# First attention: its moves with one run per partition, and the next pair's weights and bias tables issued by ACT in a queue of its own

## The chip, the cores and the metric

The kernel runs on one core of a Trainium2 chip. The metric is the device time of one execution in microseconds (us), as the median of several runs. The kernel before took 1401.15 us (three runs, 1399.33 to 1402.80).

The core has five engines with instruction streams of their own, and they meet through semaphores. TensorE (PE) does matmuls; its weight loads are shown as PEld. VectorE is DVE, ScalarE is ACT, GpSimd is POOL, and SyncE is SP, which here issues the DMAs. In the profile, SPq is the queue of SP in which DMAs are issued.

## What is computed

The program is a chain of four layers on a token matrix x of 2 x 1024 tokens with 128 features, each of the form x = x + layer(layernorm(x)): an attention with a relative position bias, a mixture of eight experts, a second attention of another kind, and a feed-forward layer. The change is in the first attention alone:

```
q, k, v = x @ Wq, x @ Wkv          # 16 heads of 64 features
dots = q @ k.T / 8 + bias          # bias[h, i, j] depends on j - i alone
out = softmax(dots) @ v            # per head and batch
x = x + out.reshape(...) @ Wo + bo
```

Everything is in 32-bit floating point.

## The kernel before, in words

The function bias_attention holds the first attention. The 16 heads are worked on in 8 pairs, and for each pair the two batches are two units, so there are 16 units (u). A unit has 8 steps (m counts them over all units, 128 in all); a step treats 128 queries of both heads of the pair against all 1024 keys.

What one step does:

- TensorE multiplies queries and keys into the PSUM tensor scores (qk, L275), for both heads.
- VectorE adds the bias and finds the negated row maximum (bias_max, L385), one instruction per head. The bias of a head comes from a table in SBUF (bias_table), in which partition p holds the bias row shifted by p, so that a slice of it is the bias of a tile of queries.
- ACT takes the exponential with the row sum (exponent, L443), and VectorE inverts the sum (invert_sum, L389).
- POOL scales the rows by the inverse (L435).
- The probabilities have to be turned, so that keys lie along the partitions. For one of the four (step, head) tiles in each group of two steps TensorE turns them (turn_probs, L326) into the PSUM tensor turned, and ACT copies them to probsT (copy_turned, L450). For the other three, VectorE transposes blocks of 32 x 32 into the tensor flat (turn_flat, L395), which leaves each block in the right form but in the wrong quarter of the partitions; 16 DMAs per group then move blocks between the four quarters of 32 partitions, from flat to probsT (move, L250). Each of them moves three rows of 256 numbers for each of 32 partitions.
- TensorE multiplies the turned probabilities with v (pv, L341) four steps later, 16 matmuls of 256 columns per step.

Beside this, in the first steps of a unit TensorE makes the queries, keys and values of the next unit (project, L297, and project_v, L305), which ACT copies out of PSUM (copy_projection, L466 and L472). In the last two steps of a unit it multiplies the finished output of an earlier unit by Wo (project_out, L318), and VectorE adds that to x (add_out, L403). Every fourth step ACT copies half a unit's output out of out_ps (store_half, L459).

What sets the order: each engine's program is written out by hand in order of m. TensorE does turn_probs(m), the projection, qk(m + 2) and pv for step m - 4. VectorE does bias_max(m + 2) for both heads, the reciprocals and the transposes of step m + 1. ACT does copy_turned(m), copy_projection and the exponentials of step m + 2. scores has a single buffer, so qk(m) waits for bias_max(m - 1). The tensor flat has two buffers, so a transpose for group G waits until the move of group G - 2 has landed (semaphore moved); probsT has three.

All DMAs are issued by SP. Its program first loads the weights and tables of pairs 0 and 1 (load, L240 and L242: three weight tiles of 64 KB and two tables of 960 KB) together with some smaller tensors. Then it does move(G) for G = 0 to 63, and after the move of the first group of pairs 1 to 6 it waits until the additions of the pair before are done and loads the tables and weights of the next pair, into the buffers of that pair's parity:

```
for G in range(GROUPS):
    move(G)
    pair, part = divmod(G, BATCH * TILE_STEPS // PER_GROUP)
    if part == 0 and 0 < pair < L0_PAIRS - 1:
        sp.wait_ge(biased, 2 * TILE_STEPS * BATCH * pair)
        load(pair + 1)
```

Of the kernel before, what the change touches and what calls it, by code (L numbers as in the profile page):

```python
# [4 lines left out]
FP32 = mybir.dt.float32  # L5
# [6 lines left out]
P = 128  # L12
# [167 lines left out]
def bias_attention(nc, S, Wq, Wkv, Wo, bo, gate_w):  # L180
# [26 lines left out]
    with ExitStack() as held:  # L207
# [6 lines left out]
        neg_max = held.enter_context(nc.sbuf_tensor("neg_max", [P, RING, 2], FP32))  # L214
        sums = held.enter_context(nc.sbuf_tensor("row_sums", [P, RING, 2], FP32))
        inv = held.enter_context(nc.sbuf_tensor("row_inv", [P, RING, 2], FP32))
        flat = held.enter_context(nc.sbuf_tensor("flat", [P, FLAT_RING, FLAT_ROWS, QUADS, PER_QUAD], FP32))
        probsT = held.enter_context(nc.sbuf_tensor("probsT", [P, GROUP_RING, 2 * PER_GROUP, QUADS, PER_QUAD], FP32))
        OT = held.enter_context(nc.sbuf_tensor("OT", [P, BATCH, SEQ], FP32))
        wo = held.enter_context(nc.sbuf_tensor("wo", [P, L0_PAIRS, DIM], FP32))  # L220
        bo_rows = held.enter_context(nc.sbuf_tensor("bo_rows", [P, DIM], FP32))
# [6 lines left out]
            turned[:, n * BANK:(n + 1) * BANK] for n in range(V_PARTS)]  # L228
        def product(u, n):
            return FIRST[n] if u == 0 else proj[:, :]  # L230
        def pv_steps(m):
            lag = m - PV_LAG
            return (lag // PER_GROUP, lag % PER_GROUP) if 0 <= lag < STEPS else None
        @block.sync
        def _(sp):
            def load(pair):
                parity = pair % 2
                for n, src in enumerate((Wq[:, pair * P:(pair + 1) * P], Wkv[:, pair * P:(pair + 1) * P],
                                         Wkv[:, L0_HEADS * DH + pair * P:L0_HEADS * DH + (pair + 1) * P])):
                    sp.dma_start(W[:, parity, n, :], src).then_inc(weights_in[parity], 16)  # L240
                for h in range(2):
                    sp.dma_start(table[:, parity, h, :],  # L242
                                 toeplitz_rows(S.bias_vec, 2 * pair + h)).then_inc(tables_in[parity], 16)
            def move(G):
                sp.wait_ge(flat_turned, FLAT_ROWS * (G + 1))
                if G >= GROUP_RING:
                    sp.wait_ge(pv_done, G - GROUP_RING + 1)
                for src in range(QUADS):
                    for dst in range(QUADS):
                        sp.dma_start(probsT[dst * BLOCK:(dst + 1) * BLOCK, G % GROUP_RING, 1:4, src, :],  # L250
                                     flat[src * BLOCK:(src + 1) * BLOCK, G % FLAT_RING, :, dst, :]).then_inc(moved[G % 2], 16)
            load(0)
            sp.dma_start(bo_rows[:, :], bo.partition_broadcast(P)).then_inc(bo_in, 16)
            sp.dma_start(wo[:, :, :], Wo.rearrange("(a p) n -> p a n", p=P)).then_inc(S.wo_in, 16)
            load(1)
            sp.dma_start(S.gateT[:, :], gate_w.rearrange("e d -> d e"),
                         allow_slow_non_contiguous=True).then_inc(S.gate_in, 16)
            for G in range(GROUPS):
                move(G)
                pair, part = divmod(G, BATCH * TILE_STEPS // PER_GROUP)  # L260
                if part == 0 and 0 < pair < L0_PAIRS - 1:
                    sp.wait_ge(biased, 2 * TILE_STEPS * BATCH * pair)
                    load(pair + 1)
        @block.tensor
        def _(pe):
            def qk(m):
# [62 lines left out]
            def pv(G, part):  # L329
                u = G * PER_GROUP // TILE_STEPS  # L330
                b, slot = u % BATCH, G % GROUP_RING
                if part == 0:
                    pe.wait_ge(turned_copied, G + 1)
                    pe.wait_ge(moved[G % 2], 256 * (G // 2 + 1))
                    pe.wait_ge(proj_copied, COPIES * (u + 1))
                    if G % 2 == 0 and G >= 2:
                        pe.wait_ge(half_stored, G // 2)
                cols = slice((G % 2) * GQ, (G % 2 + 1) * GQ)
                for kb in range(KB // 2 * part, KB // 2 * (part + 1)):
                    for h in range(2):  # L340
                        last = pe.matmul(out_ps[h * DH:(h + 1) * DH, cols], v[:, b, kb, h * DH:(h + 1) * DH],  # L341
                                         probsT[:, slot, 2 * h:2 * h + 2, :, kb * BLOCK:(kb + 1) * BLOCK],
                                         start=kb == 0, stop=kb == KB - 1)
                if part == 1:
                    last.then_inc(pv_done, 1)
# [25 lines left out]
        @block.vector  # L371
        def _(dve):
            def bias_max(m, h):
                u, t = divmod(m, TILE_STEPS)
                parity = (u // BATCH) % 2
                if t == 0 and u % BATCH == 0:
                    dve.wait_ge(tables_in[parity], 32 * (u // 4 + 1))
                dve.wait_ge(scores_ready, m + 1)
                if m >= RING:
                    if (m - RING) % PER_GROUP == 0 and h == 0:  # L380
                        dve.wait_ge(probs_turned, (m - RING) // PER_GROUP + 1)
                    else:
                        dve.wait_ge(flat_turned, flat_rows(m - RING, h))
                dve.nop(nofuse=True)
                dve.tensor_tensor_reduce(probs[:, m % RING, h, :], scores[:, h, :], table[:, parity, h, t * P:t * P + SEQ],  # L385
                                         -1.0, 3e38, ALU.add, ALU.min, neg_max[:, m % RING, h:h + 1]).then_inc(biased, 1)
            def invert_sum(m, h):
                dve.wait_ge(exp_done, 2 * m + h + 1)
                dve.reciprocal(inv[:, m % RING, h:h + 1], sums[:, m % RING, h:h + 1]).then_inc(sums_inverted, 1)  # L389
            def turn_flat(m, h):  # L390
                G, s = divmod(m, PER_GROUP)
                dve.wait_ge(probs_scaled, 2 * m + h + 1)
                if s == 0 and G >= FLAT_RING:
                    dve.wait_ge(moved[G % 2], 256 * (G // 2))
                dve.transpose(flat[:, G % FLAT_RING, 2 * h + s - 1, :, :].rearrange("p q (k j) -> p q k j", j=BLOCK),  # L395
                              probs[:, m % RING, h, :].rearrange("p (k q j) -> p q k j", q=QUADS, j=BLOCK)).then_inc(flat_turned, 1)
            def add_out(u, part):
                if u == 0 and part == 0:
                    dve.wait_ge(bo_added, 1)
                dve.wait_ge(out_projected, OUT_PARTS * u + part + 1)  # L400
                tile = (u % BATCH) * TPB + 4 * part
                rows = S.X[:, tile:tile + 4, :].rearrange("p a b -> p (a b)")
                dve.tensor_tensor(rows, rows, proj[:, :], ALU.add).then_inc(out_added, 1)  # L403
            for m in range(LOOK):
                for h in range(2):
                    bias_max(m, h)
                for h in range(2):
                    invert_sum(m, h)
            turn_flat(0, 1)
            for m in range(STEPS):  # L410
                u, t = divmod(m, TILE_STEPS)
                if m + LOOK < STEPS:
                    bias_max(m + LOOK, 0)
                    bias_max(m + LOOK, 1)
                    invert_sum(m + LOOK, 0)
                if (m + 1) % PER_GROUP == 1:
                    turn_flat(m + 1, 0)
                if m + LOOK < STEPS:
                    invert_sum(m + LOOK, 1)
                if m + 1 < STEPS:  # L420
                    turn_flat(m + 1, 1)
                ahead, at = divmod(m + 1, TILE_STEPS)
                if at >= COPIES and 1 <= ahead < UNITS:
                    add_out(ahead - 1, at - COPIES)
            for part in range(OUT_PARTS):
                add_out(UNITS - 1, part)
# [11 lines left out]
        def _(act):  # L438
# [6 lines left out]
            def copy_turned(m):  # L445
                G, s = divmod(m, PER_GROUP)
                act.wait_ge(probs_turned, G + 1)
                if G >= GROUP_RING:
                    act.wait_ge(pv_done, G - GROUP_RING + 1)
                act.activation(probsT[:, G % GROUP_RING, s, :, :].rearrange("p q (k j) -> p k q j", j=BLOCK),  # L450
                               turned[:, :].rearrange("p (k q j) -> p k q j", q=QUADS, j=BLOCK),
                               ACT.Copy).then_inc(turned_copied, 1)
            def store_half(n):
# [25 lines left out]
            for m in range(STEPS):  # L479
                u, t = divmod(m, TILE_STEPS)  # L480
                if m % PER_GROUP == 0:
                    copy_turned(m)
                if t < COPIES and u + 1 < UNITS:
                    copy_projection(u + 1, t)
                if m + LOOK < STEPS:
# [1367 lines left out]
```

## Time and profile before

| | |
|---|---|
| median of three runs | 1401.15 us |
| the profiled execution | 1405.52 us |
| its span, first to last instruction | 1403.6 us |
| TensorE busy | 1222.0 us (87%) |
| VectorE busy | 975.3 us (69%) |
| ACT busy | 650.0 us (46%) |
| POOL busy | 591.4 us (42%) |
| granted TensorE clock, mean of the span | 0.910 |
| DMA packets of SP's queue | 139042, 128.60 MB, 35.6% of 16 engines |

The span begins with the first instruction and ends with the last; the execution's time holds some 2 us more. Busy time is the time in which an engine worked on instructions; waiting and the issuing of DMAs don't count. The granted clock is the share of full speed that TensorE was given: 1.0 is 2.4 GHz, and 0.5 is 1.2 GHz; a value between them is a mean over a stretch that has both. The first attention lies between about 20 and 772 us of the span.

### The profile page before, as it was taken

What the parts mean: (1) busy time and instruction counts of PE and PEld (TensorE: products, weight loads), DVE (VectorE), ACT (ScalarE), POOL (GpSimd) and SP (SyncE); (2) the same over time, 40 slices, a digit from 0 to 9 for tenths busy, and PEclk for the clock granted to TensorE, in tenths of its full rate; (3) what the DMA queues carried; (4) which work ended last, traced back from release to release, by engine and by line L of the source; (5) the groups of instructions that cost most, each with busy time, mean ns of one, the idle gap of its engine ahead of it and who ended that gap; (6) DMA issues with size and microseconds to landing.
All of it is one profiled execution on the core that took longest, in us unless ns stands there. A gap on an engine that the chain in (4) does not pass through costs nothing. (4 is left out here: it accounts for less than half of the span.)

```text
span 1403.6 us, 20925 instructions
## 1 busy us (share of the span) xinstructions
PE 1222.0 (87%) x7037; PEld 734.9 (52%) x7037; DVE 975.3 (69%) x2159; ACT 650.0 (46%) x1290; POOL 591.4 (42%) x344
## 2 busy tenths in 40 slices
PE   5899899998998989999986799996799987966565
PEld 2345555454554545545544566663477666845444
DVE  4788688787887878878882544446577787173796
ACT  2666466564655656656651222222577771012221
POOL 1776567675766666766671000000133332010143
PEclk9999999999999999999998699997899996576597
DMA  5355756657557575575554000000000001010000
GB/s 171 98 145 145 196 147 180 162 143 195 149 148 194 144 195 147 144 194 148 146 145 109 23 24 12 22 12 24 9 1 2 3 1 46 19 27 1 0 8 22
DMA packets 139143, 129.87 MB, mean 93 GB/s; under 512 B 22556, under 2 KB 136160, under 8 KB 138992
## 3 DMA queue, kind: packets, MB, share of 16 engines
q1 hardware_dynamic: 139042, 128.60, 35.6%
q8 instruction: 54, 0.88, 0.3%
q14 instruction: 47, 0.39, 0.1%
HBM read 26.64 MB, written 1.23 MB: 20 GB/s over the span
## 5 line engine op out<-in xcount | busy, mean ns | idle before, releaser
L435 POOL TENSOR_TENSOR probs<-probs,row_inv 128x1024 f32<-128x1024 f32 x256 | 479.2, 1893 | 229.4 <-DVE row_inv L389 229.4
L443 ACT ACTIVATE probs<-probs,neg_max 128x1024 f32<-128x1024 f32 x256 | 293.6, 1148 | 286.3 <-DVE neg_max L385 286.3
L385 DVE CUSTOM_DVE_ANT_0 probs<-scores,bias_table 128x1024 f32<-128x1024 f32 x256 | 301.1, 1211 | 30.4 <-PE scores L275 29.3
L341 PE MATMUL out_ps<-probsT,v 128*64 128x256 f32 x2048 | 260.9, 399 | 32.9 <-issue 26.9
L275 PE MATMUL scores<-kT,qT 64*128 64x512 f32 x1024 | 256.0, 618 | 14.9 <-DVE neg_max L385 14.5
L395 DVE STREAM_TRANSPOSE flat<-probs 128x1024 f32<-128x1024 f32 x192 | 234.0, 1231 | 44.3 <-DMA probsT<-flat 44.0
L341 PEld LDWEIGHTS out_ps<-probsT,v 128*64 128x64 f32 x2048 | 143.4, 141 | 185.6 <-issue 107.0
L275 PEld LDWEIGHTS scores<-kT,qT 64*128 64x128 f32 x1024 | 88.7, 187 | 133.0 <-issue 72.2
L548 PE MATMUL hidden_ps<-XT,w 128*128 128x512 f32 x256 | 118.2, 605 | 0.7 <-DVE hidden L618 0.7
L721 POOL TENSOR_TENSOR l_probs_n<-l_probs,l_inv 128x1024 f32<-128x1024 f32 x32 | 60.5, 1892 | 112.4 <-DVE l_inv L847 112.4
L1068 POOL MEMSET XLT<- 128x64 f32 x4 | 0.4, 151 | 233.8 <-POOLq L115 233.8
L389 DVE RECIPROCAL row_inv<-row_sums 128x1 f32<-128x1 f32 x256 | 39.3, 153 | 84.7 <-ACT probs L443 84.7
L580 ACT ACTIVATE silu<-hidden_ps 128x512 f32<-128x512 f32 x64 | 38.2, 597 | 128.9 <-PE hidden_ps L548 128.9
L618 DVE TENSOR_TENSOR hidden<-silu,hidden_ps 128x512 f32<-128x512 f32 x64 | 44.0, 687 | 68.5 <-ACT silu L580 68.4
L548 PEld LDWEIGHTS hidden_ps<-XT,w 128*128 128x128 f32 x256 | 47.2, 195 | 48.6 <-issue 47.1
L326 PE MATMUL turned<-ident,probs 128*128 128x128 f32 x512 | 70.0, 280 | 0.6 <-POOL probs L435 0.6
L558 PEld LDWEIGHTS y_ps<-w2s,hidden 128*128 128x128 f32 x512 | 60.7, 192 | 18.6 <-DVE hidden L618 18.1
L326 PEld LDWEIGHTS turned<-ident,probs 128*128 128x128 f32 x512 | 55.0, 141 | 27.0 <-issue 22.1
L1724 POOL TENSOR_TENSOR f_rounded_y<-f_rounded_y,f_magic 128x704 f32<-128x704 f32 (+1 forms) x12 | 18.5, 1540 | 115.8 <-DVE f_rounded_y L1496 115.8
L297 PE MATMUL proj<-XT,w_qkv 128*128 128x512 f32 x120 | 64.5, 619 | 1.4 <-ACT qT L466 0.7
L450 ACT ACTIVATE probsT<-turned 128x1024 f32<-128x1024 f32 x64 | 64.4, 1007 | 0.0
L558 PE MATMUL y_ps<-w2s,hidden 128*128 128x128 f32 x512 | 62.5, 275 | 1.4 <-DVE hidden L618 1.4
(267 smaller groups left out, 1615.1 us busy)
## 6 DMA issues: line engine op xcount, KB each, us to landing
probsT<-flat SPq DMA_DIRECT2D x1024, 96.0 KB, 2.2
bias_table<-bias_vec SPq DMA_DIRECT2D x16, 960.0 KB, 7.3
w<-in_L_ffn_w SPq DMA_DIRECT2D x16, 128.0 KB, 2.1
X<-in_L_attn_x SPq DMA_DIRECT2D x2, 512.0 KB, 5.0
w_qkv<-in_L_attn_Wkv SPq DMA_DIRECT2D x16, 64.0 KB, 2.0
w2s<-in_L_ffn_w SPq DMA_DIRECT2D x8, 128.0 KB, 2.3
slot_rows<-rank_dram SPq DMA_DIRECT2D x2, 512.0 KB
out<-X SPq DMA_DIRECT2D x4, 256.0 KB, 2.3
```

Source lines behind the costliest of these rows:

```text
L275: last = pe.matmul(scores[:, h, half * BANK:(half + 1) * BANK], qT[h * DH:(h + 1) * DH, b, t * P:(t + 1) * P], kT[h * DH:(h + 1) * DH, b, ...
L297: pe.matmul(product(u, n), W[:, parity, which, :], tokens, start=True, stop=True).then_inc(projected, 1)
L326: last = pe.transpose(turned[:, kb * P:(kb + 1) * P], probs[:, m % RING, 0, kb * P:(kb + 1) * P], S.ident[:, :])
L341: last = pe.matmul(out_ps[h * DH:(h + 1) * DH, cols], v[:, b, kb, h * DH:(h + 1) * DH], probsT[:, slot, 2 * h:2 * h + 2, :, kb * BLOCK:(kb ...
L385: dve.tensor_tensor_reduce(probs[:, m % RING, h, :], scores[:, h, :], table[:, parity, h, t * P:t * P + SEQ], -1.0, 3e38, ALU.add, ALU.min ...
L395: dve.transpose(flat[:, G % FLAT_RING, 2 * h + s - 1, :, :].rearrange("p q (k j) -> p q k j", j=BLOCK), probs[:, m % RING, h, :].rearrange ...
L435: pool.tensor_tensor(probs[:, m % RING, h, :], probs[:, m % RING, h, :], inv[:, m % RING, h:h + 1].broadcast_to([P, SEQ]), ALU.mult).then_ ...
L443: act.activation(probs[:, m % RING, h, :], probs[:, m % RING, h, :], ACT.Exp, bias=neg_max[:, m % RING, h:h + 1], scale=-1.0, accum_out=su ...
L450: act.activation(probsT[:, G % GROUP_RING, s, :, :].rearrange("p q (k j) -> p k q j", j=BLOCK), turned[:, :].rearrange("p (k q j) -> p k q ...
L548: last = pe.matmul(hidden_ps[:, half, n, :], w13[:, parity, n, half * P:(half + 1) * P], S.XT[:, c * BANK:(c + 1) * BANK], start=True, sto ...
L558: last = pe.matmul(y_ps[:, j % 2, t * P:(t + 1) * P], hidden[:, j % 2, half, t * P:(t + 1) * P], w2s[:, parity, half, :], start=half == 0, ...
L721: pool.tensor_tensor(probs_n[:, s % RING, :, :, :].rearrange("p h t k -> p (h t) k"), probs[:, s % RING, :, :, :].rearrange("p h t k -> p ...
```

## The change

The tensors flat and probsT get their dimensions in another order: the quarter of the partitions comes ahead of the row. For one pair of source and destination quarters, the three rows of a partition then lie one behind the other on both sides, and each DMA of a move has one run of 768 numbers (3072 bytes) per partition where it had three of 256. The transposes of VectorE, the copy of ACT and the PV matmul of TensorE address the new order; they handle the same elements in the same order as before.

The function load moves out of SP's program and takes the issuing queue as an argument. The loads of pairs 0 and 1 stay with SP. Those of pairs 2 to 7 are issued by ACT, at steps 16, 32, ... 96, after copy_turned and before copy_projection, with the wait that SP had. They go into ACT's own DMA queue, where nothing else is issued.

```
-        flat = ...("flat", [P, FLAT_RING, FLAT_ROWS, QUADS, PER_QUAD], FP32))
-        probsT = ...("probsT", [P, GROUP_RING, 2 * PER_GROUP, QUADS, PER_QUAD], FP32))
+        flat = ...("flat", [P, FLAT_RING, QUADS, FLAT_ROWS, PER_QUAD], FP32))
+        probsT = ...("probsT", [P, GROUP_RING, QUADS, 2 * PER_GROUP, PER_QUAD], FP32))
...
+        def load(queue, pair):
+            parity = pair % 2
+            for n, src in enumerate((Wq[:, pair * P:(pair + 1) * P], Wkv[:, pair * P:(pair + 1) * P],
+                                     Wkv[:, L0_HEADS * DH + pair * P:L0_HEADS * DH + (pair + 1) * P])):
+                queue.dma_start(W[:, parity, n, :], src).then_inc(weights_in[parity], 16)
+            for h in range(2):
+                queue.dma_start(table[:, parity, h, :],
+                             toeplitz_rows(S.bias_vec, 2 * pair + h)).then_inc(tables_in[parity], 16)
...
-                        sp.dma_start(probsT[dst * BLOCK:(dst + 1) * BLOCK, G % GROUP_RING, 1:4, src, :],
-                                     flat[src * BLOCK:(src + 1) * BLOCK, G % FLAT_RING, :, dst, :]).then_inc(moved[G % 2], 16)
-            load(0)
+                        sp.dma_start(probsT[dst * BLOCK:(dst + 1) * BLOCK, G % GROUP_RING, src, 1:4, :],
+                                     flat[src * BLOCK:(src + 1) * BLOCK, G % FLAT_RING, dst, :, :]).then_inc(moved[G % 2], 16)
+            load(sp, 0)
...
             for G in range(GROUPS):
                 move(G)
-                pair, part = divmod(G, BATCH * TILE_STEPS // PER_GROUP)
-                if part == 0 and 0 < pair < L0_PAIRS - 1:
-                    sp.wait_ge(biased, 2 * TILE_STEPS * BATCH * pair)
-                    load(pair + 1)
...
-                                         probsT[:, slot, 2 * h:2 * h + 2, :, kb * BLOCK:(kb + 1) * BLOCK],
+                                         probsT[:, slot, :, 2 * h:2 * h + 2, kb * BLOCK:(kb + 1) * BLOCK].rearrange("p q s j -> p s q j"),
...
-                dve.transpose(flat[:, G % FLAT_RING, 2 * h + s - 1, :, :].rearrange("p q (k j) -> p q k j", j=BLOCK),
+                dve.transpose(flat[:, G % FLAT_RING, :, 2 * h + s - 1, :].rearrange("p q (k j) -> p q k j", j=BLOCK),
...
-                act.activation(probsT[:, G % GROUP_RING, s, :, :].rearrange("p q (k j) -> p k q j", j=BLOCK),
+                act.activation(probsT[:, G % GROUP_RING, :, s, :].rearrange("p q (k j) -> p k q j", j=BLOCK),
...
                 if m % PER_GROUP == 0:
                     copy_turned(m)
+                pair, step = divmod(m, TILE_STEPS * BATCH)
+                if step == 0 and 0 < pair < L0_PAIRS - 1:
+                    act.wait_ge(biased, 2 * TILE_STEPS * BATCH * pair)
+                    load(act, pair + 1)
                 if t < COPIES and u + 1 < UNITS:
                     copy_projection(u + 1, t)
```

## Rows read from the trace of the kernel before

**Rows 1.** Timeline of VectorE: start us, us, engine, line; two unit starts.

```profile
435.19 1.21 DVE L385 CUSTOM_DVE_ANT_0 probs<-scores,bias_table 128x1024 f32<-128x1024 f32 x1
...
477.47 1.23 DVE L385 CUSTOM_DVE_ANT_0 probs<-scores,bias_table 128x1024 f32<-128x1024 f32 x1
```

**Rows 2.** Busy time by stretch: us, then PE, PEld, DVE, ACT, POOL, clock, DMA.

```profile
116.00:165.00 49.00, 43.97 (x272) 23.50 (x270) 36.11 (x64) 26.60 (x44) 30.75 (x17) 0.97 0.71 181
165.00:208.00 43.00, 43.00 (x258) 22.83 (x257) 35.51 (x62) 26.60 (x44) 28.99 (x16) 0.96 0.59 147
208.00:254.00 46.00, 43.61 (x276) 23.35 (x276) 35.40 (x63) 26.60 (x44) 30.91 (x17) 1.00 0.70 183
...
297.00:345.00 48.00, 43.56 (x272) 23.06 (x270) 35.37 (x63) 26.60 (x44) 30.45 (x17) 0.97 0.69 180
...
387.00:435.00 48.00, 43.74 (x278) 23.43 (x276) 35.48 (x62) 26.61 (x44) 30.85 (x17) 1.00 0.70 180
435.00:477.00 42.00, 42.00 (x254) 22.32 (x250) 35.43 (x63) 26.59 (x44) 28.58 (x16) 0.96 0.60 150
477.00:525.00 48.00, 44.37 (x276) 23.70 (x276) 36.25 (x64) 26.60 (x44) 31.33 (x17) 0.98 0.70 181
...
567.00:614.00 47.00, 43.75 (x273) 23.22 (x273) 35.72 (x63) 26.60 (x44) 31.18 (x17) 0.98 0.70 181
```

**Rows 3.** Waits of VectorE and SP's queue: us in total, times, longest.

```profile
DVE flat L395 <- DMA probsT<-flat: 44.0, 25, 6.1
...
SPq L250 <- DVE flat L395: 20.8, 5, 19.7
```

**Rows 4.** SP's queue: moves (ns min/median/max), their landing, and timeline from 289 us.

```profile
L250 SPq DMA_DIRECT2D probsT<-flat x1024: 585/599/2130, 49.2 to 760.2; - x171
...
DMA to landing us min/median/max: 2.1/2.2/7.8
...
289.46 36.08 SPq L250 DMA_DIRECT2D probsT<-flat  x54
...
328.50 88.08 SPq L250 DMA_DIRECT2D probsT<-flat  x128
```

**Rows 5.** Timeline of VectorE: the transposes of group 25, and two groups later.

```profile
321.87 1.22 DVE L395 STREAM_TRANSPOSE flat<-probs 128x1024 f32<-128x1024 f32 x1
...
343.22 1.25 DVE L395 STREAM_TRANSPOSE flat<-probs 128x1024 f32<-128x1024 f32 x1 [6.07 <-DMA probsT<-flat]
```

**Rows 6.** Busy time by stretch (columns as rows 2), at a boundary.

```profile
328.00:331.00 3.00, 3.00 (x26) 2.03 (x24) 2.84 (x7) 1.88 (x5) 1.51 (x1) 1.00 0.98 322
...
342.00:346.00 4.00, 2.79 (x14) 1.85 (x16) 2.78 (x3) 0.00 (x0) 0.00 (x0) 0.57 0.63 159
```

**Rows 7.** Other issues by SP: ns min/median/max, first and last start us.

```profile
L77 SPq DMA_DIRECT2D emb<-in_L_attn_rel_emb x1: 423/423/423, 3.4 to 3.4; - x1
...
L242 SPq DMA_DIRECT2D bias_table<-bias_vec x16: 432/432/1292, 21.0 to 597.9; - x16
L79 SPq DMA_DIRECT2D bias_vec<-bias_row x1: 308/308/308, 16.3 to 16.3; - x1
```

**Rows 8.** Timeline of the attention's end: VectorE, SP's queue, TensorE.

```profile
743.64 2.35 DVE L395 STREAM_TRANSPOSE flat<-probs 128x1024 f32<-128x1024 f32 x2
...
739.61 21.22 SPq L250 DMA_DIRECT2D probsT<-flat  x33
...
762.50 5.25 PE L341 MATMUL out_ps<-probsT,v 128*64 128x256 f32 x32 [5.02 <-issue]
```

**Rows 9.** Timeline of ACT and TensorE at the same place of a short unit.

```profile
396.55 1.01 ACT L450 ACTIVATE probsT<-turned 128x1024 f32<-128x1024 f32 x1
...
397.45 0.60 ACT L466 ACTIVATE qT<-proj 128x512 f32<-128x512 f32 x1
...
398.87 1.15 ACT L443 ACTIVATE probs<-probs,neg_max 128x1024 f32<-128x1024 f32 x1 [0.82 <-DVE neg_max L385]
399.22 0.30 PEld L297 LDWEIGHTS proj<-XT,w_qkv 128*128 128x128 f32 x2 [0.39 <-issue]
```

More of the change, by code:

```diff
@@ L216, in bias_attention @@
         inv = held.enter_context(nc.sbuf_tensor("row_inv", [P, RING, 2], FP32))
-        flat = held.enter_context(nc.sbuf_tensor("flat", [P, FLAT_RING, FLAT_ROWS, QUADS, PER_QUAD], FP32))
-        probsT = held.enter_context(nc.sbuf_tensor("probsT", [P, GROUP_RING, 2 * PER_GROUP, QUADS, PER_QUAD], FP32))
+        flat = held.enter_context(nc.sbuf_tensor("flat", [P, FLAT_RING, QUADS, FLAT_ROWS, PER_QUAD], FP32))
+        probsT = held.enter_context(nc.sbuf_tensor("probsT", [P, GROUP_RING, QUADS, 2 * PER_GROUP, PER_QUAD], FP32))
         OT = held.enter_context(nc.sbuf_tensor("OT", [P, BATCH, SEQ], FP32))
@@ L235, in _ @@
         def _(sp):
[L236 to L243, printed above, removed]
             def move(G):
@@ L249, in move @@
                     for dst in range(QUADS):
-                        sp.dma_start(probsT[dst * BLOCK:(dst + 1) * BLOCK, G % GROUP_RING, 1:4, src, :],
-                                     flat[src * BLOCK:(src + 1) * BLOCK, G % FLAT_RING, :, dst, :]).then_inc(moved[G % 2], 16)
-            load(0)
+                        sp.dma_start(probsT[dst * BLOCK:(dst + 1) * BLOCK, G % GROUP_RING, src, 1:4, :],
+                                     flat[src * BLOCK:(src + 1) * BLOCK, G % FLAT_RING, dst, :, :]).then_inc(moved[G % 2], 16)
+            load(sp, 0)
             sp.dma_start(bo_rows[:, :], bo.partition_broadcast(P)).then_inc(bo_in, 16)
             sp.dma_start(wo[:, :, :], Wo.rearrange("(a p) n -> p a n", p=P)).then_inc(S.wo_in, 16)
-            load(1)
+            load(sp, 1)
             sp.dma_start(S.gateT[:, :], gate_w.rearrange("e d -> d e"),
```

## The prediction

> **What bounds the kernel now.** I read the time by stretches first. The first attention fills the span from about 33 us to 768 us, and its 128 steps come in 16 units of 8. One unit, measured from the start of one bias addition (L385) to the eighth after it, takes 42.3 us when nothing holds it: 435.19 to 477.47 [rows 1]. Every second unit takes longer, though. The windows of the units in which SP loads the next pair's tables and weights last 49, 46, 48, 48, 48 and 47 us, and the others 42 to 43 [rows 2]. The engines' work is the same in both: ACT 26.6 us, POOL 17 or 16 instructions, VectorE about 35.5 us. What the reader should see is TensorE: in the short units it is busy for the whole window (42.00 of 42.00), in the long ones for about 43.7 of 48. So the short units are bound by TensorE and the long ones by a wait.
>
> The list of waits says whose: VectorE's 32x32 transposes (L395) waited 44.0 us in 25 places for a move to land, up to 6.1 us [rows 3]. The queue that issues the moves, SP, waited for its input in only 5 places of 64, 20.8 us, of which 19.7 is the first [rows 3]. SP is thus issuing all the time from 49 us to 761 us. A group of two steps needs 16 move issues; their median is 599 ns [rows 4], and with the gap between them 54 take 36.08 us, or 0.668 each, 128 take 88.08 us, or 0.688 each [rows 4]. That is 10.7 to 11.0 us for a group, where the TensorE-bound unit gives 42.3 / 4 = 10.6. **SP is slower than TensorE**, falls a little further behind with every group, and every eighth group adds a load: from 289.46 + 36.08 = 325.54 to 328.50, 3.0 us in which no move is issued [rows 4].
>
> One boundary in detail: the last transpose of group 25 ends at 321.87 + 1.22 = 323.09 us; SP is still issuing the move of group 24 until 325.54, then the load, and starts group 25 at 328.50, 5.4 us late [rows 4, 5]. Two groups later VectorE wants that half of flat back and stands 6.07 us [rows 5]. TensorE runs dry behind it, and from 342 to 346 us its granted clock is 0.57, a stretch partly at the lower level of 1.2 GHz [rows 6]. Stall and slow clock together make 48 us of 42.
>
> **The change part by part.**
>
> *Layout of flat and probsT.* Each move still carries 96 KB, but as one run of 3 x 256 numbers per partition, 3072 bytes, in 32 runs instead of 96 of 1024 bytes. There are still 1024 moves. What an issue of this shape takes no row shows. Below: 0.31 us, the 16-run store of the bias row; above: 0.60, no change [rows 4, 7]. The nearest row is the load of emb, also 32 runs in 32 partitions: 423 ns; tables of 128 runs take 432 [rows 7]. I take 0.43, with the gap of 0.05 between issues 0.48, or 7.7 us per group against TensorE's 10.6. Even at an unchanged 0.60 a group without disturbed issues is 16 x 0.64 = 10.2.
>
> *The consumers of the new layout.* The PV matmul, ACT's copy and VectorE's transpose handle as many elements as before, still in runs of at least 32. The matmul walks the same eight runs of 32, only their two strides change places. ACT's copy in runs of 32 takes 1.01 us, less than the exponential over straight rows with 1.15 [rows 9], so I see no price for runs and set all three at zero. The transposes lose their straight 1024-element row for four of 256; were each 0.1 us slower, a step would have 0.15 us more VectorE work, which lies under TensorE in most steps.
>
> *SP loses six loads.* 6 x 3.0 = 18 us of issue time, and the 2 MB of each load no longer stand ahead of the next group's moves. Together with the first part this makes SP's queue short enough in every unit. Then all units should go at TensorE's pace: the six long ones last 286 us together [rows 2] and would last 6 x 42.3 = 253.8, a gain of 32.2. Of the short units some are nearer 43 us (165 to 208 [rows 2]); for three of them with small waits I add an estimated 0.7 or so each, 2.3 together. **Term one: 34.5 us**, which includes the slow-clock stretches after the stalls. It can't be more, as TensorE is full in the short units; if the moves stay slow, it is less (first rival).
>
> *The tail.* The last transposes end at 745.99, but SP issues until 760.83, and the last group's PV starts at 762.50 [rows 8]. With SP on time these 16 issues begin at once: now they begin at 760.83 - 16 x 0.64 = 750.6, so 4.6 us are won, and at 0.48 instead of 0.64 each another 2.6. **Term two: 6 us** (4.6 to 7.2).
>
> *ACT takes over the six loads.* At step 16, 32, ... ACT issues five DMAs behind its copy of turned and ahead of its copy of the projection. Its wait on biased is met already: two exponentials of a later step stand ahead of it in the program. Behind the issues stand the projection copy (TensorE's next projection waits for it) and the exponentials (VectorE's reciprocals and, through POOL, TensorE wait for those). In the same place of an undisturbed unit the copy of turned runs from 396.55, the projection copy from 397.45, and the exponential starts at 398.87 after 0.82 us of idleness; TensorE's next projection starts at 399.22 [rows 9]. Five issues at 0.48 are 2.4 us. If the queue gets to them early, while ACT stands idle before its exponentials, the cost is 0. If they start with the copy of turned, the projection copy runs 398.95 to 399.55 and the exponential is 0.7 late; if they start only when that copy has ended, 1.7 late. No ACT issue stands in this trace, so 0 to 1.7 is a bound from SP's durations. Nothing catches up behind it, TensorE being full. I take 1.2 each. **Term three: minus 7 us** (0 to 10).
>
> *The table transfer.* While the tables come in, the DMA engines are 0.98 busy [rows 6] and the group's moves behind them land after up to 7.8 us instead of 2.2 [rows 4]. From then on both streams share the engines. The move of such a group may still end 3 us late; but started on time, at 323.1 in the example, it may take until the stand at 337.15 (343.22 - 6.07), 14 us for a move of 7.7 + 2. I set this at zero; cover gone, it is the second rival.
>
> Sum: 34.5 + 6 - 7 = 33.5 us. The profiled execution took 1405.5 us (span 1403.6); the median of the runs is 1401.15, 4.4 less. From the median: **1401.2 - 33.5, about 1367 us**. Its own range is all costs at their good end, 34.5 + 7.2 = 41.7, and 2 us of scatter, or 1357, up to 1374.
>
> **The rivals.**
>
> *The moves stay as slow as they are (12%).* If 3072-byte runs are issued no faster, and the long issues (up to 2130 ns [rows 4]) stay, a group costs 10.7 to 11.0, and SP is the bound still: 64 x (0.1 to 0.4) = 8 to 28 us of term one are lost. Time 1375 to 1396. For it: the trace has no other row of a move between two SBUF tensors. Against: emb's 423 ns.
>
> *The tables hold the moves up as before (5%).* The engines carry the same bytes, so the stall of about 5.3 us stays at each of six boundaries: the 32 us remain and the tail pays for ACT, some 1401. The Trainium skill, DMA: Bandwidth & Descriptors, section Issuing engines are not separate DMA queues, speaks for it: DMAs of any issuer run on the same 16 engines and interleave, and another issuer saves only the sequencer's time, usually small beside the transfer. Here the trace says it is not small: SP's issue time is what the units wait for. Against the rival: the 128 issues that begin beside the tables average 0.688 us, the 54 without tables 0.668 [rows 4], 2.6 us in all, while SP's lateness of 5.4 us goes.
>
> *ACT's issues take turns with SP's (10%).* SP's moves are in full flow when ACT loads. If every ACT issue first waits for a move's, five cost 5 x (0.60 + 0.43) = 5.2 us; the exponential is then 3.4 to 4.4 us late, 6 x that is 20 to 27 us, and the time is 1401 - 40.5 + 20 to 27, or 1381 to 1388. A page has this as a rule: the Trainium skill, Perfetto Trace Analysis, section DMA Instruction — HWDGE (DVE, Sync), has one descriptor generator shared by two sequencers, locked for each DMA. No row here can show it, as only SP issues.
>
> *Slower: ACT's queue is held for whole moves (5%).* ACT gets its turn only when SP pauses. A load would then hold the projection copy and the exponentials for most of a group's issue time. It decides from 40.5 / 6 = 6.8 us per load on; at 10 us each the time is 1401 - 40.5 + 60 = 1421. Against it: nothing in the trace orders the two queues so.
>
> **How the numbers follow.** The forecast keeps 68%. Around no change, 0.3% or 4.2 us is what a measurement of this kernel can tell. Faster by more: the forecast, the shared turns and nearly all of the slow moves, 0.90. Within it: the tables' case, 0.05. Slower: 0.05. The range from 1356 to 1389 takes in the forecast's own, the shared turns and half of the slow moves, and leaves out the rest.
>
> **What would show it.** Right: the move's median issue near 0.43, SP waiting for the transposes in most groups, VectorE's 44.0 us wait for moves below 5, all units at 42 to 43 us, no half-clock stretch between 160 and 740. The idle time before the exponentials at each load says what ACT's issues cost. Wrong would be a move issue of 0.6 with the wait still there (first rival), landings above 7 us with a stall (second), or ACT issues of 1 us and more (third, fourth).

## The result, and the profile after

The changed kernel takes 1392.5 us (median of seven runs, 1385.5 to 1395.1) against 1401.2 us (seven runs by now, with the same median): ratio 0.993, 95% interval 0.990 to 0.996. That is faster, but by 9 us where 34 were forecast, and above the range, which ended at 1389. The profiled execution is the fastest of the seven (1385.5 us, span 1383.8), while that of before was near the slowest of its runs; the two traces differ by 20 us, twice what the medians do, and the rows below have to be read with that in mind. Of the 20 us, 16 lie ahead of the last waiting PV matmuls (they start at 746.35 instead of 762.50 [rows 8]), and 4 in later stages, which the change doesn't touch. Of the 16, 2.5 stand ahead of the first move (46.6 instead of 49.2 us), where nothing changed either.

Waits of VectorE for moves, the queue of SP by line, and the DMA queues, all of the kernel after:

```profile
DVE flat L391 <- DMA probsT<-flat: 27.1, 8, 6.4
```

```profile
L250 SPq DMA_DIRECT2D probsT<-flat x1024: 507/592/1942, 46.6 to 744.1; - x171
...
DMA to landing us min/median/max: 2.0/2.1/8.5
```

```profile
q1 hardware_dynamic: 69186, 115.63, 33.3%
q10 hardware_dynamic: 4320, 12.98, 3.1%
```

The 25 waits of 44.0 us [rows 3] have become 8 of 27.1 us, but the longest is as long as before. A move's issue takes 592 ns instead of 599 [rows 4]; I had forecast 430. The packets of SP's queue have halved (139042 before), and yet the two queues together use 36.4% of the engines' time, before it was 35.6%.

Busy time by stretch, columns as in [rows 2]; first units with a load and without, then four stretches of 4 us at the first load:

```profile
113.00:158.00 45.00, 41.96 (x264) 22.37 (x260) 35.27 (x63) 26.71 (x44) 29.51 (x17) 1.00 0.75 194
158.00:201.00 43.00, 43.00 (x272) 22.77 (x272) 36.38 (x64) 26.60 (x44) 30.69 (x17) 1.00 0.61 148
201.00:247.00 46.00, 43.16 (x262) 22.85 (x258) 35.04 (x62) 26.71 (x44) 29.18 (x17) 0.96 0.72 185
...
290.00:334.00 44.00, 41.90 (x264) 22.21 (x260) 35.21 (x62) 26.71 (x44) 29.45 (x17) 1.00 0.72 192
...
376.00:422.00 46.00, 42.80 (x268) 22.74 (x268) 36.06 (x63) 26.71 (x44) 30.35 (x17) 1.00 0.71 187
...
464.00:513.00 49.00, 44.19 (x268) 23.45 (x268) 35.98 (x63) 26.71 (x44) 30.18 (x17) 0.97 0.69 178
...
555.00:601.00 46.00, 43.99 (x266) 23.03 (x264) 35.80 (x63) 26.72 (x44) 29.98 (x17) 0.96 0.70 184
```

```profile
120.00:124.00 4.00, 4.00 (x22) 1.82 (x22) 2.79 (x6) 3.87 (x7) 2.71 (x2) 1.00 0.79 204
124.00:128.00 4.00, 4.00 (x22) 1.56 (x18) 3.84 (x8) 3.14 (x6) 2.67 (x2) 1.00 1.04 318
128.00:132.00 4.00, 4.00 (x30) 2.25 (x28) 3.04 (x6) 2.23 (x4) 2.81 (x3) 1.00 0.99 290
132.00:136.00 4.00, 1.92 (x9) 0.62 (x8) 0.16 (x1) 1.55 (x4) 3.04 (x2) 1.00 1.03 254
```

The six loaded units now last 276 us together (45, 46, 44, 46, 49, 46) where they lasted 286. From 124 to 136 us the DMA engines are full. Counted by queue, the tables of ACT's queue take 0.92 of the engines from 124 to 128 us and the moves of SP's 0.09, then 0.71 and 0.32, and from 132 to 136 us the moves that have piled up take them alone. In these last 4 us VectorE works for 0.16 us and TensorE for 1.92. So there is still one stall per load, but its cause is another: before, SP started the group behind the load 3.9 to 6.6 us late; now the late group is the one whose moves are being issued when the tables come, two groups earlier than before. The timelines of ACT, and of VectorE, at this load:

```profile
120.92 1.14 ACT L439 ACTIVATE probs<-probs,neg_max 128x1024 f32<-128x1024 f32 x1
121.01 0.40 ACTq L235 DMA_DIRECT2D w_qkv<-in_L_attn_Wq  x1
121.44 0.94 ACTq L235 DMA_DIRECT2D w_qkv<-in_L_attn_Wkv  x2
...
122.41 0.58 ACTq L237 DMA_DIRECT2D bias_table<-bias_vec  x1
122.54 1.01 ACT L446 ACTIVATE probsT<-turned 128x1024 f32<-128x1024 f32 x1
123.02 0.61 ACTq L237 DMA_DIRECT2D bias_table<-bias_vec  x1
123.68 0.60 ACT L462 ACTIVATE qT<-proj 128x512 f32<-128x512 f32 x1
```

```profile
136.40 1.25 DVE L391 STREAM_TRANSPOSE flat<-probs 128x1024 f32<-128x1024 f32 x1 [4.05 <-DMA probsT<-flat]
```

ACT's queue issues the five DMAs from 121.01 on, while ACT still computes the exponential and the copies that stand ahead of them in its program; the projection copy starts 0.13 us after the copy of turned ends. At the other five loads it waits 0.2 to 0.6 us for the issues, 2.1 us in all. Their cost to ACT is nothing that matters.

### The profile page after: what moved, and what is told of

It reads as the page before. It is cut to its first block and busy times, and to the rows that moved or that the text cites. A ratio compares the mean times of both kernels' runs of the same rounds, so it can differ in the third digit from the quotient of the medians.

```text
span 1383.8 us, 20925 instructions
## 1 busy us (share of the span) xinstructions
PE 1209.6 (87%) x7037; PEld 725.7 (52%) x7037; DVE 975.0 (70%) x2159; ACT 650.9 (47%) x1290; POOL 592.5 (43%) x344
## 5 line engine op out<-in xcount | busy, mean ns | idle before, releaser
L337 PE MATMUL out_ps<-probsT,v 128*64 128x256 f32 x2048 | 256.0, 393 | 28.0 <-issue 21.1
L391 DVE STREAM_TRANSPOSE flat<-probs 128x1024 f32<-128x1024 f32 x192 | 234.0, 1231 | 27.2 <-DMA probsT<-flat 27.1
L446 ACT ACTIVATE probsT<-turned 128x1024 f32<-128x1024 f32 x64 | 64.4, 1007 | 0.0
```

Source lines behind the costliest of these rows:

```text
L391: dve.transpose(flat[:, G % FLAT_RING, :, 2 * h + s - 1, :].rearrange("p q (k j) -> p q k j", j=BLOCK), probs[:, m % RING, h, :].rearrange ...
L446: act.activation(probsT[:, G % GROUP_RING, :, s, :].rearrange("p q (k j) -> p k q j", j=BLOCK), turned[:, :].rearrange("p (k q j) -> p k q ...
```

## Experiments

The kernel before, measured beside each set of experiments, took 1402 to 1407 us; between sets, ratios compare better than times.

The first four ask where the 9 us come from and where the rest stayed. Theory A was mine after the two traces: the layout does nothing, the loads do it all.

**The layout alone.** The loads go back into SP's program:

```
             for G in range(GROUPS):
                 move(G)
+                pair, part = divmod(G, BATCH * TILE_STEPS // PER_GROUP)
+                if part == 0 and 0 < pair < L0_PAIRS - 1:
+                    sp.wait_ge(biased, 2 * TILE_STEPS * BATCH * pair)
+                    load(sp, pair + 1)
...
-                    load(act, pair + 1)
```

> The changed kernel's layout (one run of 3072 bytes per partition and move), with all loads still issued by SP between moves. Theory A, the loads are what counts: the changed kernel's gain comes from SP's freed issue time alone, since a move issue there still takes 592 ns and a 3072-byte packet (196 ns) takes as long as three of 1024 (3 x 65); this kernel is then the kernel before, ratio 1.00 within 0.003, VectorE waits about 44 us for moves. Theory B, the shape counts: fewer packets carry the gain; ratio about 0.993, the wait for moves near 27 us.

Measured: 1392.8 us, ratio 0.9936 (0.9915 to 0.9956), VectorE's wait 30.6 us in 14 places. **Theory A fell**, and theory B's numbers came, though nothing here shows its reason, fewer packets. The timeline of SP's queue in this kernel gives seven stretches of moves between the loads:

```profile
46.52 95.64 SPq L250 DMA_DIRECT2D probsT<-flat  x144
...
144.79 86.19 SPq L250 DMA_DIRECT2D probsT<-flat  x128
...
233.63 85.45 SPq L250 DMA_DIRECT2D probsT<-flat  x128
...
322.02 86.76 SPq L250 DMA_DIRECT2D probsT<-flat  x128
...
411.43 85.47 SPq L250 DMA_DIRECT2D probsT<-flat  x128
...
499.54 85.83 SPq L250 DMA_DIRECT2D probsT<-flat  x128
...
588.02 159.21 SPq L250 DMA_DIRECT2D probsT<-flat  x240
```

They sum to 684.6 us. In the kernel before, the same seven sum to 695.0; the fourth of them is in [rows 4], 88.08 against 86.76 here. So 1024 issues cost 10.5 us less, 10 ns each: the median accounts for 7, the issues above 0.7 us (42 before, 44 here) for 1. Since SP's queue has no slack, 10 ns per issue can be worth the 9 us of run time; that they are is inferred from the sizes, and from what the extra issue below costs.

**ACT's loads alone,** in the layout of before (the declarations of flat and probsT and the five places that address them, as in the diff above, taken back).

> The layout of before (three runs of 1024 bytes), with the later loads issued by ACT. Theory A: the whole gain, ratio about 0.993, VectorE waits 25 to 30 us for moves in the six units with a load, the other units at 42.2 to 42.3 us. Theory B: ratio 1.00 within 0.003, a wait near 44 us.

Measured: 1400.1 us, ratio 0.9974 (0.9963 to 0.9984), VectorE's wait 33.6 us in 15 places. SP is rid of 18 us of load issues, and 3 us of it arrive. From its first move to its last SP takes 707.4 us instead of 711.7: it now waits for VectorE in 10 places instead of 5, while VectorE waits for moves that come in beside the tables. The two parts of the change give 0.6% and 0.3%, together 0.7%.

**No later loads.** The loads of pairs 2 to 7 are left out:

```
-                if step == 0 and 0 < pair < L0_PAIRS - 1:
-                    act.wait_ge(biased, 2 * TILE_STEPS * BATCH * pair)
-                    load(act, pair + 1)
...
-                    pe.wait_ge(weights_in[parity], 48 * (u // 4 + 1))
+                    pe.wait_ge(weights_in[parity], 48)
```

> The changed kernel without the loads of weights and tables for pairs 2 to 7 (pairs 2 to 7 use the data of pairs 0 and 1, so that part of the computation differs): what the loads cost in all. Theory A: every unit takes 42.2 us, no wait for moves except at the very end, and the time falls by the six stalls and their half-clock stretches, about 24 us below the changed kernel: 1366 to 1372, ratio 0.976 to 0.98. Theory C, SP's issuing at 10.1 to 11.3 us per group is a bound by itself: stalls appear without loads too, once SP has fallen two groups behind, and the time stays above 1380.

Measured: 1375.1 us, ratio 0.979 (0.977 to 0.981). The loads cost the changed kernel some 17 us by times (1392.5 less 1375.1) and 19 by ratios; but the time did not get down to the 1366 to 1372 of theory A, nor stay above the 1380 of theory C. Theory C's mechanism is there all the same: VectorE waits 18.9 us for moves in 35 places, none longer than 1.6 us, and SP starts its groups 2 to 4 us late nearly everywhere.

**The tables in pieces,** 8 for the two tables of a pair (PIECES = 8), one per step.

```
+                if step < PIECES and 0 < pair < L0_PAIRS - 1:
+                    if step == 0:
+                        act.wait_ge(biased, 2 * TILE_STEPS * BATCH * pair)
+                        load_weights(act, pair + 1)
+                    load_piece(act, pair + 1, step)
```

> The changed kernel with the same bytes of tables, but each pair's two tables cut into 8 pieces of 480 columns (245 KB), of which ACT issues one per step over 8 steps; the weights go whole at the first of them. Theory A, the stall is the group of moves that shares the DMA engines with 2 MB at once: each piece delays a move by under 1 us, the six stalls go, 1366 to 1375, near the kernel without late loads. Theory D, the bytes or ACT's issuing cost the same wherever they stand: no better than the changed kernel, 1388 or more.

Measured: 1377.3 us, ratio 0.981 (0.979 to 0.983): as good as no loads at all, within the intervals, with all the bytes loaded; 2 us above theory A's range, and 11 below theory D's. It is not the bytes that cost, nor ACT's issuing, but that 2 MB come at once in the middle of a group's moves.

The next four ask what exactly is late, and what an issue costs.

**A third buffer of flat.** Ring and semaphores moved go from 2 to 3.

```
-    PER_GROUP, GROUP_RING, FLAT_RING = 2, 3, 2
+    PER_GROUP, GROUP_RING, FLAT_RING = 2, 3, 3
...
-                    dve.wait_ge(moved[G % 2], 256 * (G // 2))
+                    dve.wait_ge(moved[G % FLAT_RING], 256 * (G // FLAT_RING))
```

> The changed kernel with three buffers of flat instead of two, so that VectorE needs the move of group G - 3 and not of G - 2. Theory E, two causes in one place: a load makes the group under way land 5 to 8 us after its last issue instead of 1.5, and VectorE has less slack than that. A third buffer adds 10.6 us of slack: no stall at the loads, VectorE's wait for moves under 5 us, time 1364 to 1374. Theory F, TensorE's PV matmuls, which need the same moves four steps later, would then stall in VectorE's place: waits for moves move to L337 and the time stays above 1380.

Measured: 1396.2 us, ratio 0.993 (0.991 to 0.995): nothing won against the changed kernel. VectorE never waits for a move now, as theory E said, but theory F is right: TensorE stands instead, in its timeline at the first load:

```profile
131.79 1.99 PE L271 MATMUL scores<-kT,qT 64*128 64x512 f32 x8
138.35 3.52 PE L337 MATMUL out_ps<-probsT,v 128*64 128x256 f32 x16 [4.58 <-issue]
141.80 1.20 PE L293 MATMUL proj<-XT,w_qkv 128*128 128x512 f32 x2
```

The PV matmuls of step 2G + 4 need the same late move at about the same time: it lands at 138.26 us, and they start at 138.35. The 16 of them then take 3.52 us instead of 1.95: from 138 to 142 us the granted clock is 0.57, partly at the lower level, where it was 1.00 before the idle stretch.

**Four of 16 moves issued by ACT.**

```
+                if m % PER_GROUP == 1:
+                    move(act, m // PER_GROUP, range(3, QUADS))
```

> The changed kernel with 12 of a group's 16 moves issued by SP and 4 by ACT, behind its exponentials of the odd step. Theory E, issue time of SP's queue is the bound: SP needs 7.9 us for a group instead of 10.6, ACT's issues run while ACT computes, and the last moves of a loaded group are issued 2.7 us earlier, so that the stalls shrink to 1 to 3 us each and the end of the stage comes 2 us earlier: 1362 to 1378. Theory G, the issues of both queues take turns at one generator: SP's issues grow from 592 ns towards 750 or more while ACT issues, nothing is won, 1388 or more.

Measured: 1387.6 us, ratio 0.987 (0.983 to 0.991), between the two theories. SP starts every group on time, and its median issue stays at 594 ns beside ACT's 614 (the two lines below), so theory G's turns don't occur. But ACT's own queue pays, as its timeline shows:

```profile
L248 SPq DMA_DIRECT2D probsT<-flat x768: 507/594/2380, 47.0 to 746.4; - x192
L248 ACTq DMA_DIRECT2D probsT<-flat x256: 514/614/2037, 49.3 to 740.7; - x128
```

```profile
172.83 1.26 ACTq L248 DMA_DIRECT2D probsT<-flat  x2
174.19 0.60 ACT L455 ACTIVATE OT<-out_ps 128x512 f32<-128x512 f32 x1 [1.37 <-issue]
```

Four issues last longer than the exponential that covers them, and the copies behind them start 1.37 us late. Units without a load last 43.5 to 44.9 us here, where they lasted 42.2.

This run also shows what it was not made for: VectorE waits for no move at all, although the tables are whole. ACT reaches the load later, as its timeline shows:

```profile
130.40 1.02 ACTq L237 DMA_DIRECT2D bias_table<-bias_vec  x2
```

By 130.6 us SP has issued the last of its moves of the group whose transposes ended at 123.0. In the changed kernel the tables were issued at 122.41 us, while SP issued the group of that time until 131.3. So a whole load holds up the moves that are issued behind it. A load placed between two groups' moves, with nothing else changed, was not tried.

**One more issue per group,** a copy from XT to a spare tile, which the kernel doesn't use:

```
+                if G > 0:
+                    sp.wait_ge(spare_in, 16 * G)
+                sp.dma_start(spare[:, :], S.XT[0:BLOCK, 0:FLAT_ROWS * PER_QUAD]).then_inc(spare_in, 16)
```

> The changed kernel with a 17th DMA of the same shape per group, from XT to a spare tile that nobody reads: the suspected cost, doubled in a small dose. Theory E: SP's queue needs 0.64 us more for each of 64 groups, 41 us in all, and since a group of SP (10.6 us) is as long as a group of TensorE (10.55) most of it comes through: 25 to 41 us over the changed kernel, 1417 to 1434. Theory H, not issue time but the landing or the bytes hold VectorE: 1/16 more bytes, under 10 us, below 1402.

Measured: 1424.0 us, ratio 1.012 (1.006 to 1.018); over the changed kernel that is 31.5 us by times and some 26 by ratios (0.993), for 41 us of added issue time. Theory E. The wait in the edit is for the copy of the group before, which has long landed: SP goes on 0.04 us after its last move. So SP's queue has no slack against TensorE. What it costs as it is, only taking issues away can show (twelve moves, below).

**A probe of the issue itself,** 25 DMAs ahead of the first move:

```
+            shapes = (("sb32", 32, 768, False), ("sb128", 128, 768, False), ("hbm32", 32, 768, True), ("sb32s", 32, 64, False), ("sb64", 64, 768, False))
...
+                    src = Wkv[0:parts, 0:wide] if hbm else S.XT[0:parts, 0:wide]
+                    sp.dma_start(spare[n][0:parts, 0:wide], src).then_inc(spare_in, 16)
```

> The changed kernel with 25 DMAs into spare tiles ahead of the first move, five of each shape: 32 partitions x 3072 bytes from SBUF, 128 x 3072 from SBUF, 32 x 3072 from HBM, 32 x 256 bytes from SBUF, 64 x 3072 from SBUF. What sets the 592 ns of a move's issue? Theory I, both ends in SBUF: all SBUF shapes near 592, the HBM one near 430. Theory J, few partitions: all of 32 near 592, whatever the source and the bytes, 128 near 430, 64 between them. Theory K, bytes: the 256-byte shape clearly below the others.

SP's queue by line in that kernel:

```profile
L262 SPq DMA_DIRECT2D spare<-XT x20: 502/594/1677, 28.2 to 58.4; - x20
L262 SPq DMA_DIRECT2D spare<-in_L_attn_Wkv x5: 343/421/466, 47.6 to 49.4; - x5
```

Theory I: source SBUF 594 ns at the median over all four shapes; source HBM 421 ns for exactly the shape of a move. By shape, with five issues each, the medians from SBUF are 591 ns (32 x 3072 bytes), 592 (32 x 256), 597 (64 x 3072) and 616 (128 x 3072), so partitions add little and bytes nothing. The target was SBUF in every case. The emb row from which I took 0.43 us [rows 7] has an HBM source.

Last, how the two causes stand to each other, and a better kernel.

**Twelve moves instead of 16,** the last quarter's blocks left at zero; whole tables.

```
-                for src in range(QUADS):
+                for src in range(QUADS - 1):
```

> The changed kernel with 12 moves per group instead of 16: the blocks that come from the last quarter of the partitions are left out and stay zero (so that part of PV differs); ACT's loads stay whole. The suspected cost taken away, without giving it to another engine. Theory E, issue time of SP's queue together with the late landing at a load: SP needs 7.7 us per group, is always on time, and has 2.9 us more room at a load, where 3.1 to 6.4 were missing: 1358 to 1372. Theory M, the whole tables alone hold a group up, whatever SP's own pace: the six stalls of 3 to 6 us with their half-clock stretches stay, 1380 or more.

Measured: 1369.2 us, ratio 0.976 (0.974 to 0.979), theory E: 23 us less than the changed kernel. A quarter of the moves' bytes is gone too, which this run cannot tell from the issues. SP waits for VectorE in all 64 groups. Yet VectorE's list of waits still has, one per load:

```profile
DVE flat L393 <- DMA probsT<-flat: 14.1, 6, 4.0
```

The whole tables still hold up a queue that is on time, only less. A group's 12 issues take 8.0 us on average, close to the 7.7 that the prediction had for its 16. So these stalls would most likely have stood in its way even if an issue had taken 0.43 us.

**Cut tables and four moves on ACT in two steps.** Moves 12 and 13 behind the exponentials of the odd step, 14 and 15 behind those of the next even step.

> The kernel with table pieces, and 12 of 16 moves issued by SP, 2 by ACT behind the exponentials of the odd step and 2 behind those of the even step. Theory E: SP is on time, and two issues (1.3 us) fit under ACT's exponentials (2.3 us), unlike four (2.6 us), so that the ordinary units keep 42.2 us: 1360 to 1370, the fastest so far. Theory N, any move issued by ACT costs its queue: units of 43 us and more, 1378 or above.

Measured: 1365.7 us, ratio 0.973 (0.971 to 0.976).

**Cut tables and two moves on ACT.**

```
+                if m % PER_GROUP == 1:
+                    move(act, m // PER_GROUP, range(14, 16))
```

> The kernel with table pieces, 14 of 16 moves issued by SP and 2 by ACT in the odd step. Theory E: SP needs 9.3 us per group against TensorE's 10.55, which is enough: 1362 to 1372. Theory N: ordinary units longer than 42.3 us, 1376 or above, as for the kernel with pieces alone (1377).

Measured: **1360.7 us, ratio 0.970** (0.967 to 0.973), the fastest. The kernel with 2 and 2 is where theory E had it; this one is a little below its range, and theory N is out for two issues at a time. Units of this kernel, with a load and without, by stretch:

```profile
199.00:241.00 42.00, 42.00 (x264) 22.36 (x264) 35.42 (x62) 27.06 (x44) 29.71 (x17) 1.00 0.72 191
241.00:283.00 42.00, 42.00 (x266) 22.31 (x264) 35.43 (x63) 26.91 (x44) 29.72 (x16) 1.00 0.62 161
```

TensorE is full in both, at full clock, and no wait of VectorE for a move is left in its list. This is the state that I had forecast for the changed kernel.

**Whole tables and two moves on ACT,** the fourth combination.

> The changed kernel, tables whole, with 14 of 16 moves issued by SP and 2 by ACT in the odd step: the last of the four combinations of whole or cut tables and of SP alone or with ACT. So far, whole with SP alone 1392.5, cut with SP alone 1377.3, cut with two moves on ACT 1360.7. Theory E, both parts add up (SP's pace some 17 us, the late landings some 15): 1373 to 1379. Theory O, either part alone takes away the stall at a load, and the rest is SP's pace: 1361 to 1367. Theory P, the whole load is what holds a group up, and SP's pace matters only once it is gone: 1385 or more.

Measured: 1384.1 us, ratio 0.984 (0.981 to 0.986). The time lies between the sum (E) and the whole load as a lid (P), but the kernel before took 1406.6 us beside these runs. Against the 1402 or so that the theories were counted from, the ratio is 1379 us (1376 to 1383): at the upper end of theory E, and neither O nor P. SP starts every group but the last on time or 0.4 us late, and still VectorE waits once per load:

```profile
DVE flat L391 <- DMA probsT<-flat: 20.2, 6, 5.0
```

The last moves of these six groups land 8.4 to 11.4 us after their issue. So the landing beside the tables is a cause by itself, without any lateness of SP. A part of the loss may be ACT's: its projection copy waits for issues in six places, 9.4 us in all, where the changed kernel had 2.1. In ratios to the kernel before:

| | 16 moves by SP | 14 by SP, 2 by ACT |
|---|---|---|
| tables whole | 0.993 | 0.984 |
| tables in 8 pieces | 0.981 | 0.970 |

The moves on ACT alone give 0.9%, the pieces alone 1.2%, and both together 2.3%; what this has over the sum is within the intervals.

## Why the prediction was wrong

- **What bounds the kernel** was right: SP's queue against TensorE's 42.3 us per unit. The extra issue (+26 to 31 us), the twelve moves (-23 us) and the fastest kernel, all of whose sampled units last 42 to 43 us, show both halves.
- **The issue of the new shape, 0.43 us, was the first step that failed.** I took the row nearest in runs and partitions; what counts is that the source is in SBUF. It takes 592 ns, near the upper bound of 0.60 that I had named. The sentence that even at 0.60 a group takes 10.2 us holds only without disturbed issues, as it says, and those did not go away: 684.6 us for 1024 issues, in the kernel with the new layout alone, are 10.7 us per group, still no faster than TensorE's 10.6. That was the first rival, with 12%; its 1375 to 1396 us take in the result, though not by its mechanism alone. (64 x (0.1 to 0.4) are 6 to 26 us; its 8 to 28 come out with 10.57 in place of 10.6.)
- **The table transfer, set at zero, was the second.** I reckoned that a move may take 14 us from the transposes to its landing. The room is 14.3 us, but the group under way at the load needs 17.4 to 20.6: it starts 0.2 to 2.4 us late, takes 10 to 11 us to issue, and its last DMA lands 5.8 to 8.5 us after its issue instead of 2.1. The last of these three counts most: with SP on time and 14 moves it still lands late (the fourth combination). This was the second rival, to which I gave 5%. The sentence of the Trainium skill that I drew on there (DMA: Bandwidth & Descriptors, section Issuing engines are not separate DMA queues), that DMAs of all issuers share the same engines and interleave, agrees with the trace: from 124 to 132 us the engines are 0.99 to 1.04 busy with both, though the moves get only 0.09 and 0.32 of them. Its other half, that one only saves the sequencer's time, holds for the loads; that this is usually small does not hold for the moves, of which two in 16 given to ACT were worth 0.9%.
- **Term one, 34.5 us,** was therefore the ceiling and not the gain. From the first unit's start to the sixteenth's (bias additions), the trace before has 667.1 us, that of the changed kernel 653.8, and that of the fastest kernel 631.7. So 13.3 us came with the change, and the fastest kernel, with 35.4, reaches the ceiling: 40.5 us in all below the kernel before by medians (1401.2 and 1360.7; 42 by its own comparison), against the 34.5 + 6 of terms one and two.
- **Term two, the tail, 6 us,** did not come: SP is still behind at the end. From the end of the last transposes to the last PV matmuls it takes 16.3 us (730.07 to 746.35); before it was 762.50 - 745.99 = 16.5 [rows 8]. In the fastest kernel it takes 12.3.
- **Term three, ACT's issues, minus 7 us,** was nearly 0, the good end of its bound: 2.1 us of waits of the projection copy at six loads. ACT's queue issues while ACT computes. The third rival, turns between the queues, is refuted at the size that I gave it: SP's median does not move (594 ns beside ACT's moves; 593 for the 27 moves of the changed kernel that ran beside an issue of ACT), though ACT's loads take 0.3 to 0.7 us per issue.
- **Stride and run changes of the three consumers, zero:** right. Transposes 1231 ns before and after, ACT's copy 1007 both times.

What stays open: why some issues take 1 to 2 us. They turn 16 x (0.592 + 0.04) = 10.1 us per group into 10.7, and by that count SP would keep up without them. No run tried that. Issues above 0.9 us come every 20 to 21 us at the median in the traces of both kernels. Open too is why the shape of the move saves 7 ns.

## What to carry to other kernels

When one queue issues without a pause, count its issues and their mean, long ones included, against the period of the engine that you think is the bound; a difference of 1% per group decides, and a saving of 10 ns per issue is then worth more than moving a whole load. A prefetch that is far from its deadline should be cut into pieces that fit between the small urgent transfers; another queue alone does not protect those. Placing it where no urgent transfer follows may do as well; one run hints at it. And price an operation from a row with the same source and target memories before you look at its shape.

## What I had not expected of the hardware

- An issue from SBUF takes some 0.6 us in SP's queue, 592 ns for 32 partitions of 256 bytes and 616 for 128 of 3072 (medians of five); one from HBM takes 421 ns with 32 of 3072, where one from SBUF takes 591.
- Two queues did not get equal parts of the DMA engines. With both at work, ACT's tables took 0.92 of them and SP's moves 0.09, from 124 to 128 us in the changed kernel.
- Three times longer runs did not make the transfer cheaper between SBUF tiles: a packet of 3072 bytes took 196 ns on average in the changed kernel, one of 1024 bytes 65 in the kernel before. The DMA queue of the kernel with the new layout alone, against 139042 packets and 35.6% before:

```profile
q1 hardware_dynamic: 73506, 128.60, 36.4%
```

- ACT can issue DMAs beneath its own computation: five with 0.6 us of delay at most, two under an exponential at no cost that shows, four with 1.4 us of delay.
- A DMA issue is no unit of fixed size: the longest moves took 1942 to 2380 ns against a median of 592 to 594.
